# Two pairs' products with the values in one run, four buffers of exponentials, and heads gathered by their own columns, in a cross-attention kernel

## The diff under test

Four buffers hold exponentials instead of two; the two new ones lie in arrays that other phases use (HN and XN). At every even step the products with the values of two pairs of the batch before are issued in one run, and none at the odd steps. The transposes of the maxima (`turn_maxima`) stand directly ahead of such a run and no longer behind it; keys, values and queries of the next batch stand at other steps, mostly the odd ones. `select` gathers each head by its own 56 columns, in twice as many products of half the length, and stands at step 7 before the second bank of row scores; the result needs one reciprocal and one product of 56 columns, where before there were 112 columns and two further operations to join the heads. The bias of the values is multiplied with the output weights once at the start of a phase and added with the bias of the output. `project` comes a batch later.

```diff
-        pT = sb("pT", [C, 2, KCH * ROWS])
+        pT2 = sb("pT", [C, 2, KCH * ROWS])
+        pT = [pT2[:, 0, :], pT2[:, 1, :], HN[:, 0:KCH * ROWS], XN[:, 0:KCH * ROWS]]
         pv_sb = sb("pv_sb", [C, 2, HALF * ROWS])
-        rrec = sb("rrec", [C, ROWS])
-        o_nrm = sb("o_nrm", [C, ROWS])
-        oTa = sb("oTa", [C, T])
+        rrec = sb("rrec", [C, T])
+        obias = sb("obias", [C, 1])
         oT = sb("oT", [C, T])
         zero = sb("zero", [C, 1])
...
             def turn_maxima(b, g):
 
-                bank = (m0_ps, m1_ps)[g]
                 pe.wait_ge(mpart_ready, 2 * b + g + 1)
                 for tt in range(HALF):
                     for r in (0, QW):
-                        mm = pe.matmul(bank[r:r + 2, tt * T:(tt + 1) * T], mpart[:, g * HALF + tt, :], res["identb"][:, r:r + T], start=True, stop=True)
+                        mm = pe.matmul(m0_ps[r:r + 2, tt * T:(tt + 1) * T], mpart[:, g * HALF + tt, :], res["identb"][:, r:r + T], start=True, stop=True)
                 mm.then_inc(mT_done, 1)
...
                 for j in range(KCH):
                     g = j % 4
                     m = keys_of(j)
-                    mm = pe.matmul(pv_ps[32 * g:32 * g + 32, (t % HALF) * ROWS:(t % HALF + 1) * ROWS], vx[0:m, s, j, t, :], pT[0:m, t % 2, j * ROWS:(j + 1) * ROWS], start=(j < 4), stop=(j >= KCH - 4))
+                    mm = pe.matmul(pv_ps[32 * g:32 * g + 32, (t % HALF) * ROWS:(t % HALF + 1) * ROWS], vx[0:m, s, j, t, :], pT[t % 4][0:m, j * ROWS:(j + 1) * ROWS], start=(j < 4), stop=(j >= KCH - 4))
                 mm.then_inc(pv_done, 1)
...
             def select(b):
 
                 pe.wait_ge(pv_taken, 2 * b + 2)
                 for what in range(2):
-                    for t in range(PAIRS):
-                        g = t // 2
-                        mm = pe.matmul(m1_ps[32 * g:32 * g + 32, what * C:what * C + ROWS], res["gather"][:, what, t % 2, :], pv_sb[:, t // HALF, (t % HALF) * ROWS:(t % HALF + 1) * ROWS],
-                                       start=(t % 2 == 0), stop=(t % 2 == 1))
+                    for parity in range(2):
+                        for h in range(2):
+                            for g in range(HALF):
+                                t = 2 * g + parity
+                                c = t % HALF * ROWS + h * T
+                                mm = pe.matmul(m1_ps[32 * g:32 * g + 32, what * T:(what + 1) * T], res["gather"][:, what, parity, h, :], pv_sb[:, t // HALF, c:c + T],
+                                               start=(parity + h == 0), stop=(parity + h == 2))
                 mm.then_inc(sel_done, 1)
 
             def project(b):
@@ -605,72 +610,61 @@
                 b = 2 * i + s
                 for t in range(PAIRS):
                     row_scores(i, s, t, 0, first)
-
-                    if t == 0 and not last:
+                    if t == 1 and not last:
                         if not first:
                             pe.wait_ge(ctx_dma[1 - s], 16 * (i + s))
-                        if b:
-                            pe.wait_ge(mT_ready, 4 * b - 2)
+                            pe.wait_ge(mT_ready, 4 * b)
                         keys(1 - s, 0)
-                    if t == 1 and not last:
+                    if t == 2 and not last:
                         pe.wait_ge(krest_ready, SB * (b + 1) + 1)
                         keys(1 - s, 1)
-                    if t == 2 and not last:
+                    if t == 3 and not last:
                         pe.wait_ge(krest_ready, SB * (b + 1) + 2)
                         keys(1 - s, 2)
-                    if t == 3:
-                        pe.wait_ge(v_ready, SB * b + 1)
-                        values(s, 1)
-                    if t == 4:
+                    if t == 5:
                         pe.wait_ge(v_ready, SB * b + 2)
                         values(s, 2)
-                    if t == 5 and not last:
-                        pe.wait_ge(v_ready, SB * b + 3)
-                        place_queries(b + 1)
                     if t >= 5:
                         key_scores(b, s, t - 5, (0, 1), first)
                     elif not first:
                         key_scores(b - 1, 1 - s, t + PAIRS - 5, (0, 1), False)
+                    if t == 7 and not first:
+                        pe.wait_ge(v_ready, SB * b + 3)
+                        select(b - 1)
                     row_scores(i, s, t, 1, first)
                     if t >= 5:
                         key_scores(b, s, t - 5, (2,), first)
                     elif not first:
                         key_scores(b - 1, 1 - s, t + PAIRS - 5, (2,), False)
-
-                    if t == 6 and not first:
-                        if last:
-                            pe.wait_ge(v_ready, SB * b + 3)
-                        else:
-                            pe.wait_ge(qpack_ready, 2 * b + 4)
-                        select(b - 1)
-
-                    if t >= 6:
-                        weigh(b, s, t - 6, first)
-                    elif not first:
-                        weigh(b - 1, 1 - s, t + PAIRS - 6, False)
-                    row_scores(i, s, t, 2, first)
-
                     if t == 0 and not first:
-                        if b > 1:
-                            pe.wait_ge(out_taken, b - 1)
                         turn_maxima(b - 1, 1)
-                    if t == 1:
-                        if not first:
-                            pe.wait_ge(mT_ready, 4 * b)
-                        values(s, 0)
-                    if t == 3 and masked and not last:
-                        pe.wait_ge(krest_ready, SB * (b + 1) + 3)
-                        sum_penalties(b + 1)
                     if t == 4:
                         if last:
-                            pe.wait_ge(mT_ready, 4 * b - 2)
+                            pe.wait_ge(mT_ready, 4 * b)
                         elif masked:
                             pe.wait_ge(qlive_ready, b + 2)
                         else:
                             pe.wait_ge(krest_ready, SB * (b + 1) + 3)
                         turn_maxima(b, 0)
-                    if t == 7 and not first:
-                        project(b - 1)
+                    if t % 2 == 0 and not first:
+                        weigh(b - 1, 1 - s, t, b == 1)
+                        weigh(b - 1, 1 - s, t + 1, b == 1)
+                    if t == 0 and b > 1:
+                        project(b - 2)
+                    row_scores(i, s, t, 2, first)
+                    if t == 1:
+                        if b > 1:
+                            pe.wait_ge(out_taken, b - 1)
+                        values(s, 0)
+                    if t == 3:
+                        pe.wait_ge(v_ready, SB * b + 1)
+                        values(s, 1)
+                        if masked and not last:
+                            pe.wait_ge(krest_ready, SB * (b + 1) + 3)
+                            sum_penalties(b + 1)
+                    if t == 5 and not last:
+                        pe.wait_ge(mT_ready, 4 * b + 2)
+                        place_queries(b + 1)
 
...
+            pe.matmul(pv_ps[:, 0:1], wo[:, :], bias[:, 3:4], start=True, stop=True).then_inc(bias_done, 1)
...
             def exps(b, t, first):
                 n = PAIRS * b + t
                 act.wait_ge(t_done, 2 * n + 1)
-                if not (first and t < 2):
-                    act.wait_ge(pv_done, n - 1)
-                act.activation(pT[:, t % 2, 0:2 * TB * ROWS].rearrange("p (k w) -> p k w", k=2), sT_ps[:, 0:2, 0:TB * ROWS], ACT.Exp).then_inc(p_ready, 1)
+                if not (first and t < 4):
+                    act.wait_ge(pv_done, n - 3)
+                act.activation(pT[t % 4][:, 0:2 * TB * ROWS].rearrange("p (k w) -> p k w", k=2), sT_ps[:, 0:2, 0:TB * ROWS], ACT.Exp).then_inc(p_ready, 1)
                 act.wait_ge(t_done, 2 * n + 2)
-                act.activation(pT[:, t % 2, 2 * TB * ROWS:], sT_ps[:, 2, 0:TB * ROWS], ACT.Exp).then_inc(p_ready, 1)
+                act.activation(pT[t % 4][:, 2 * TB * ROWS:], sT_ps[:, 2, 0:TB * ROWS], ACT.Exp).then_inc(p_ready, 1)
...
-            def take_first_heads(b):
-
-                act.wait_ge(onrm_ready, b + 1)
-                act.activation(oTa[:, :], o_nrm[:, 0:T], ACT.Identity, bias=bias[:, 3:4], scale=res["headsel"][:, 0:1]).then_inc(oTa_ready, 1)
-
...
@@ -861,14 +852,9 @@
             def normalise(b):
 
                 dve.wait_ge(sel_done, b + 1)
-                dve.reciprocal(rrec[:, :], m1_ps[:, C:C + ROWS]).then_inc(recip_ready, 1)
+                dve.reciprocal(rrec[:, :], m1_ps[:, T:2 * T]).then_inc(recip_ready, 1)
                 dve.wait_ge(recip_ready, b + 1)
-                dve.tensor_tensor(o_nrm[:, :], m1_ps[:, 0:ROWS], rrec[:, :], ALU.mult).then_inc(onrm_ready, 1)
-
-            def join_heads(b):
-
-                dve.wait_ge(oTa_ready, b + 1)
```

(96 more changed lines are left out.)

## What the kernel has to compute

```python
def _L1_xattn_ref(q, k, v, Wq, bq, Wk, bk, Wv, bv, Wo, bo):
    H, D = (16, 8)
    qh, kh, vh = split(q @ Wq.T + bq), split(k @ Wk.T + bk), split(v @ Wv.T + bv)
    attn = jax.nn.softmax(jnp.einsum('bhqd,bhkd->bhqk', qh, kh) * D ** (-0.5), axis=-1)
    out = jnp.einsum('bhqk,bhkd->bhqd', attn, vh)
    return join(out) @ Wo.T + bo
# layer 0: the same, with scores = where(mask == 0, -1e9, scores)
x = x + jnp.tanh(g_xattn[0]) * _L0_xattn_ref(_layernorm(x), ctx_1024, ctx_1024, mask, ...)
x = x + jnp.tanh(g_ffn[0]) * _L0_ffn_ref(_layernorm(x), ...)
x = x + jnp.tanh(g_xattn[1]) * _L1_xattn_ref(_layernorm(x), ctx_1024, ctx_1024, ...)
x = x + jnp.tanh(g_ffn[1]) * _L1_ffn_ref(_layernorm(x), ...)
```

## The kernel as it stood

| | |
|---|---|
| median of 3 runs | 2297.31 us (2296.44 to 2298.17) |
| the profiled execution | 2297.3 us, span 2295.5 us, granted clock 0.958 |
| TensorE busy | 2137.1 us (93%), 31,398 products |
| VectorE busy | 1565.9 us (68%) |
| ScalarE busy | 1335.0 us (58%) |
| GpSimd busy | 827.5 us (36%) |

### One profiled run, no edit

The page is one execution under the profiler, slowest core; times in us unless marked ns, Lnnn a source line. Parts: engine busy times, 40 slices in busy tenths (PEclk is TensorE's granted clock), DMA queues, the critical chain, the costliest instruction groups (busy, mean ns, idle before and its releaser), DMA issues. The chain is left out here.

```text
span 2295.5 us, 78599 instructions
## 1 busy us (share of the span) xinstructions
PE 2137.1 (93%) x31398; PEld 1526.3 (66%) x31398; DVE 1565.9 (68%) x4611; ACT 1335.0 (58%) x2314; POOL 827.5 (36%) x697
## 2 busy tenths in 40 slices
PE   4899999999999999989987869999999999999699
PEld 2577777777777677758874447777677767767455
DVE  3677767777777677746744567777777777777567
ACT  2466666666666666632332247777777767767454
POOL 4555555555555555305530032232222223222000
PEclk7899999999999999989986879999999999999889
DMA  5555555555555555410000055545544554554200
GB/s 151 140 148 140 142 143 143 135 144 144 142 139 147 135 143 143 113 34 2 0 15 3 32 122 138 134 109 128 132 120 115 136 130 109 131 139 98 76 8 11
DMA packets 87292, 247.62 MB, mean 108 GB/s; under 512 B 17296, under 2 KB 19672, under 8 KB 86640
## 3 DMA queue, kind: packets, MB, share of 16 engines
q1 hardware_dynamic: 78384, 197.38, 35.6%
q10 hardware_dynamic: 8640, 46.08, 7.1%
HBM read 91.96 MB, written 0.92 MB: 40 GB/s over the span
## 5 line engine op out<-in xcount | busy, mean ns | idle before, releaser
L826 DVE CUSTOM_DVE_ANT_0 p_scratch<-p_row_ps,p_maskb 128x500 f32<-128x500 f32 x768 | 503.3, 674 | 257.7 <-issue 246.6
L828 DVE TENSOR_REDUCE p_mxp<-p_row_ps 128x1 f32<-128x500 f32 x768 | 496.3, 674 | 176.9 <-PE p_row_ps L548 175.3
L571 PEld LDWEIGHTS p_sT_ps<-p_qpack,p_kpack 128*128 128x128 bf16 (+1 forms) x6144 | 439.9, 100 | 215.1 <-issue 55.2
L548 PE MATMUL p_row_ps<-p_kpack,p_qpack 128*128 128x500 bf16 x1536 | 548.0, 381 | 36.7 <-DVE p_mxp L828 14.2
L571 PE MATMUL p_sT_ps<-p_qpack,p_kpack 128*128 128x112 bf16 (+1 forms) x6144 | 547.9, 213 | 7.0 <-ACT p_qpack L744 2.1
L712 ACT ACTIVATE p_pT<-p_sT_ps 128x896 f32<-128x896 f32 x512 | 468.8, 916 | 62.2 <-PE p_sT_ps L571 54.4
L457 POOL TENSOR_TENSOR p_kpart<-p_krest,p_zero 128x500 bf16<-128x500 f32 x192 | 197.0, 1026 | 639.2 <-DVE p_krest L851 639.0
L587 PE MATMUL p_pv_ps<-p_pT,p_vx 128*32 128x112 f32 (+1 forms) x12288 | 405.7, 263 | 6.1 <-issue 4.9
L587 PEld LDWEIGHTS p_pv_ps<-p_pT,p_vx 128*32 128x32 f32 (+1 forms) x12288 | 285.7, 109 | 49.1 <-issue 7.4
L567 PE MATMUL p_sT_ps<-p_pen,identb 128*128 128x448 bf16 (+2 forms) x1024 | 284.3, 306 | 3.2 <-ACT p_qpack L744 1.9
L714 ACT ACTIVATE p_pT<-p_sT_ps 128x448 f32<-128x448 f32 x512 | 278.1, 543 | 0.0
(11 more groups left out here) (239 smaller groups left out, 2382.7 us busy)
## 6 DMA issues: line engine op xcount, KB each, us to landing
p_kpack<-p_kpart SPq DMA_DIRECT2D x768, 187.5 KB, 6.3
x_ctxT<-in_ctxT ACTq DMA_DIRECT2D x60, 750.0 KB, 7.5
p_maskb<-in_mask SPq DMA_DIRECT2D x64, 328.1 KB
p_maskT<-in_maskT SPq DMA_DIRECT2D x32, 336.0 KB, 6.8
e_w<-in_w SPq DMA_DIRECT2D x2, 2048.0 KB
x_ctxT<-in_ctxT SPq DMA_DIRECT2D x2, 1500.0 KB
p_kpack<-p_ones SPq DMA_DIRECT2D x8, 375.0 KB
p_qsel<-in_qsel SPq DMA_DIRECT2D x1, 1536.0 KB
```

The costliest lines, as they stand in the source:

```text
L548: pe.matmul(row_ps[:, (SB * t + k) % 2, 0:SW], qpack[:, s, t, :, :].rearrange("x h q -> x (h q)"), kpack[:, s, t, k * SW:(k + 1) * SW], st ...
L571: mm = pe.matmul(sT_ps[0:m, k, c:c + ROWS].rearrange("x (h q) -> x h q", q=T), kpack[:, s, t, j * KC:j * KC + m], qpack[:, s, t, :, 0:T], ...
L826: dve.tensor_tensor_reduce(scratch[:, turn, :], bank, maskb[:, s, k * SW:(k + 1) * SW].bitcast(F32), 1.0, -3.0e38, ALU.add, ALU.max, mxp[: ...
L828: dve.tensor_reduce(mxp[:, t, k:k + 1], bank, AX.X, ALU.max).then_inc(s_taken, 1)
```

## Forecast, written ahead of the run

TensorE was taken to bound the kernel. Per batch +2.0 + 0.3 - 0.9 = 1.4 us, about +90 us over 64 batches, lowered to +65 for overlap, gave 2362 us, range 2285 to 2410.

## On the chip

Change in run time: +6.5%.

The changed kernel takes 2448.6 us (2439.22 to 2449.88, 4 runs) where the kernel before takes 2297.08: a ratio of 1.065 [1.063, 1.067], 151.5 us slower. The forecast was slower, at 2362 us and at most 2410.

What follows compares the result with a forecast made beforehand.

Steps and rivals of the forecast that it cites:

- Joining two runs of values saves an entry and an exit, about 0.22 us: TensorE's narrow products: five runs a batch instead of eight, 3 x 0.22 = 0.66 us saved.
- 0.3 us more was said: Gather: 64 records of half the length add 0 to 0.8 us a batch; 0.3 was taken.
- The 0.80 us of the kernel before: Old gather on TensorE: its 32 records were read as taking 0.80 us, 25 ns each.
- The transposes come about 1.9 us sooner and wait: Maxima's transposes stand ahead of the values, about 1.9 us sooner; VectorE must by then have reduced a row and split maxima.
- 0.7 us was said: Middle of a batch: TensorE loses about 0.7 us waiting for VectorE's chain, as at the batch's end.
- 1.7 us was said: Batch's end: VectorE's chain takes 3.3 us against 1.6 us of TensorE work, so 1.7 us of new waiting.
- About +90 us in sum: All 64 batches: net +2.0 + 0.3 - 0.9 = 1.4 us a batch, about +90 us.
- The step from +90 to +65: Whole kernel: the sum of about +90 us was lowered to +65 because parts may overlap.
- counted as a product that leaves a stretch: Ahead of the maxima's transposes: a product of keys or values has left, so they come about 1.9 us sooner.
- It would end faster if VectorE ran far enough ahead: Rival, chance of faster 0.20: maxima split in time, 64 x 0.6 us saved, about 2258 us.

## Afterwards

### Why it is slower, and where the forecast failed

The main cause is the new order around the joined runs, and it costs time in two ways that hide one another.

First, the transposes of the maxima stand ahead of the run of values, and TensorE comes to them before VectorE has split the maxima: 95.8 us of waits instead of 3.2. What this is worth shows where the load of the contexts is cut to 8 of 1,500 columns (the products go on with what an earlier batch left in the others), so that this transfer does not matter. There the change costs 91 us (2367.9 against 2277.2 for the old order with the same cut), and moving the transposes behind the run takes that to 12 us (2289.1). So this order is worth 79 us, and the 12 us left are hardly clear of the noise.

Second, the keys of the next batch are computed a step later. Their packing through DMA meets the load of the context as before but has less time. One unmasked batch of the changed kernel (GpSimd's last split of the keys, SyncE's issue of the twelve packing transfers, the first row product of the next batch):

```profile
1431.48 1.13 POOL L462 TENSOR_TENSOR p_kpart<-p_krest,p_kpart 128x500 bf16<-128x500 f32 x1
1432.64 10.32 SPq L406 DMA_DIRECT2D p_kpack<-p_kpart  x12
1444.97 0.37 PE L550 MATMUL p_row_ps<-p_kpack,p_qpack 128*128 128x500 bf16 x1 [2.54 <-DMA p_kpack<-p_kpart]
```

The same in the kernel before:

```profile
1700.61 1.14 POOL L459 TENSOR_TENSOR p_kpart<-p_krest,p_kpart 128x500 bf16<-128x500 f32 x1
1701.78 10.02 SPq L403 DMA_DIRECT2D p_kpack<-p_kpart  x12
1713.99 0.37 PE L548 MATMUL p_row_ps<-p_kpack,p_qpack 128*128 128x500 bf16 x1
```

In the changed kernel GpSimd ends its split at 1432.61, TensorE is ready for the row at 1442.43, 9.8 us later, and the keys let it start at 1444.97. Before, 12.2 us lay between the split's end and that row (1701.75 to 1713.99), and TensorE did not wait. The transfers did not get slower (from issue to landing 4.4 us as a median, 6.3 before); they have less room. In the whole kernel TensorE waits 44 us more for keys, stands 34 us more in stalls without a shown wait, and loses 27 us to dips of the clock.

The trace says more of these stalls. The program itself arrives through a DMA queue; the page of the changed kernel has it as (packets, MB, share of the DMA engines):

```profile
q8 instruction: 255, 4.18, 0.7%
```

All 25 stalls of more than 0.5 us (46 of the 48.6 us) end 1.2 to 1.7 us after a packet of 16 KB of this queue has landed; of all products of TensorE only 5% start that long after such a packet. So TensorE was most likely waiting for its program. With the context's load cut, one such stall of 0.7 us is left.

Cutting the context's load takes 81 us off the changed kernel and 20 off the old one, so the transfers make 61 of the 151 us (79 + 61 + 12 = 152). These shares hold in this order of taking the causes away. With the full loads, moving the transposes alone gave only 33 us, because TensorE then waited 107.8 us for keys instead of 57.9; cutting the load after that gave 127 us, 107 more than in the old order.

Point by point:

- "Joining two runs of values saves an entry and an exit, about 0.22 us": right, 0.24 us (a run of two pairs takes 1.40 us with its entry, two single runs 1.64). For the new gather, with twice as many products of half the length, 0.3 us more was said; nothing came. It takes 0.93 us up to the next wide product, the old one 0.94 where it stood alone too (four buffers and pairs in the old order). The 0.80 us of the kernel before hold no exit, since a run of values followed.
- "The transposes come about 1.9 us sooner and wait": right in kind. In the middle of a batch 0.7 us was said; it is 0.76 in the masked phase and 1.46 in the unmasked one, where GpSimd stretches the cast from 0.17 to 1.06 us. At the batch's end 1.7 us was said; an unmasked batch with the small load shows 0.46 and 0.40 us at the rows and 0.48 at the transposes, 1.3 us together.
- "About +90 us in sum", +2.0 us a batch of waiting and 0.6 less of work: this is the 91 us that the change costs when the loads are small. TensorE is then idle 129 us longer (2.0 a batch) and busy 40 us less (0.6). It is in part luck, since single terms were off and made up for one another. The step from +90 to +65, "since parts may overlap", had no row behind it and went the wrong way.
- The failed step is what the sum left out: the forecast read only TensorE's and VectorE's queues, and never asked when the keys' transfers start and end. The move of the keys by one step was counted as a product that leaves a stretch, not as a later transfer. That term, with the stalls and the dips of the clock that go away with the same load, is 61 us, or 107 if the transposes are moved first.
- "It would end faster if VectorE ran far enough ahead": with the transposes moved and the loads small the change still does not gain (2289.1 against 2277.2). Waits for VectorE's rows, 38 us against 16, and for its maxima, 11 against 3, use up the 28 us that TensorE is busy less. The joined runs alone, in the old order, make it slower by 4.1% [3.6, 4.6].

What is not settled: why the packets of the program came late. That the transfers delay them is inferred from the stalls' going with the context's load; when a packet was asked for is not in the trace. The new gather and the later `project` were not run alone. Nor was it tried whether a later load of the context, with all its data, would free the keys.

### What to carry to other kernels

In a schedule that is full on one engine, every small product is also a spacer: joining two runs empties one step and fills another, and an engine with two buffers behind it cannot even that out. Before moving a producer by a step, follow its output to the consumer, through the transfers too, and compare the time that is left with the time that they take now. And test two suspected waits together, for the one taken away alone may only uncover the other.

### What the runs showed of the hardware

- A cast of 128x4 numbers took 1.06 us instead of 0.17 beside a GpSimd subtraction of 128x500.
- With the DMA engines full (share about 1.0, 200 to 300 GB/s), TensorE stood still inside a run of ready products for up to 3.5 us; without the context's load such idle time fell from 48.6 to 2.8 us. The stalls ended 1.2 to 1.7 us after a 16 KB packet of the queue that carries the program had landed.
- With the context's load cut, the packing transfers of the keys landed 3.9 us after their issue instead of 6.3 in the old order (medians), and 3.5 instead of 6.5 in the changed kernel with the transposes behind the values. The Trainium skill, "DMA: Bandwidth & Descriptors", section "Queues, rings and completion order", says that each DMA engine takes turns between the queues that have work. These medians agree with it; it says nothing of the stalls.
- After a stall of 1.65 us the granted clock fell to 0.50 for about 3 us and then came back to 1.00.
- 64 narrow f32 products of 56 columns took 0.93 us up to the next wide product, 32 of 112 columns 0.94: 12.4 and 24.3 ns from one start to the next, so halving the columns halved the time of each.
